# Expert stage begins on full token tiles after 24 of 32 are routed

**Profiler page.** How to read it: one execution, slowest core, us unless ns; L and a number is a source line. 1 busy time by engine, 2 the same in 40 slices (tenths; PEclk the granted TensorE clock), 3 DMA queues, 4 the chain that set the end, 5 groups by cost and what they waited for, 6 DMA issues and landing times.

```text
span 579.3 us, 12048 instructions
## 1 busy us (share of the span) xinstructions
PE 503.8 (87%) x3974; PEld 434.3 (75%) x3975; DVE 360.1 (62%) x931; ACT 255.4 (44%) x582; POOL 203.3 (35%) x232
## 2 busy tenths in 40 slices
PE   1568899999999999999997107999999899999983
PEld 0567688887777778888765107999999899999731
DVE  5462777767887788778876803555555555555444
ACT  3453455556666655665762103333333333333227
POOL 5426992000000570017364730333334444433400
PEclk9997799999999999999999657999999999999998
DMA  8900662000000010001011275888888678887096
GB/s 285 380 17 25 234 233 92 2 1 2 1 1 2 29 45 5 1 7 47 25 39 39 83 204 196 274 274 271 273 269 277 214 273 272 271 269 263 28 246 195
DMA packets 49292, 82.03 MB, mean 142 GB/s; under 512 B 5329, under 2 KB 34257, under 8 KB 44241
## 3 DMA queue, kind: packets, MB, share of 16 engines
q1 hardware_dynamic: 42736, 68.81, 36.7%
q0 software_dynamic: 4592, 9.62, 4.7%
q10 hardware_dynamic: 1904, 2.89, 1.4%
HBM read 60.11 MB, written 21.18 MB: 140 GB/s over the span
## 4 chain that ended last, share of the span: by engine, by line
PE 78%; DVE 5%; DMA 5%; ACT 3%; issue 3%; POOL 3%; SPq 2%; ACTq 0%; DVEq 0%; POOLq 0%
PE pD L1483 12%; PE pB L221 9%; PE pO L669 8%; PE pA L221 8%; PE pAT L648 7%; PE pO L679 5%; PE pG L1464 3%; PE pG L1465 3%; PE pU L1466 3%; PE pG L1466 3%; PE pU L1464 3%; PE pU L1465 3%; PE pAT L649 2%; POOL expert_rows L451 2%; PE pO L630 2%
## 5 line engine op out<-in xcount | busy, mean ns | idle before, releaser
L451 POOL DMA_INDIRECT expert_rows<-y_sb,slot_i x64 | 69.5, 1086 | 179.3 <-issue 121.4
L1590 POOL DMA_INDIRECT made_rows<-yt,to_i x78 | 75.4, 967 | 135.5 <-DVE yt L1564 122.8
L1546 DVE TENSOR_TENSOR hT<-pU,sg 128x512 f32<-128x512 f32 x78 | 53.8, 691 | 73.6 <-PE pU L1466 70.1
L1516 ACT ACTIVATE sg<-pG 128x512 f32<-128x512 f32 x78 | 46.6, 598 | 119.1 <-PE pG L1466 90.6
L1483 PE MATMUL pD<-w_sb,hT 128*128 x624 | 76.2, 275 | 2.4 <-DVE hT L1546 2.4
L1483 PEld LDWEIGHTS pD<-w_sb,hT 128*128 128x128 f32 x624 | 72.7, 192 | 2.8 <-issue 2.8
L1067 DVE TENSOR_TENSOR am<-pAT,causal 128x768 f32<-128x768 f32 x64 | 60.7, 948 | 18.6 <-PE pAT L649 18.5
L669 PE MATMUL pO<-am,vs 128*64 128x256 f32 (+1 forms) x512 | 55.7, 339 | 2.3 <-DVE am L1067 2.3
L648 PE MATMUL pAT<-qd,kd 64*128 64x256 f32 x256 | 45.9, 432 | 3.5 <-DVE x_sb L1008 1.8
L1464 PE MATMUL pG<-x_hi,wt 128*128 128x256 f32 x156 | 47.9, 307 | 0.0
L669 PEld LDWEIGHTS pO<-am,vs 128*64 128x64 f32 x512 | 31.1, 136 | 19.4 <-DVE am L1067 2.5
(11 more groups left out here) (236 smaller groups left out, 1216.6 us busy)
## 6 DMA issues: line engine op xcount, KB each, us to landing
wt<-expert_parts SPq DMA_DIRECT2D x39, 1024.0 KB, 5.3
xt<-expert_rows SPq DMA_DIRECT2D x39, 133.0 KB, 2.6
expert_parts<-high SPq DMA_DIRECT2D x16, 256.0 KB, 2.6
expert_parts<-w_lo SPq DMA_DIRECT2D x16, 256.0 KB, 2.4
made<-made_rows SPq DMA_DIRECT2D x16, 256.0 KB, 5.4
x_sb<-in_L_attn_x SPq DMA_DIRECT2D x4, 512.0 KB, 10.4
w_lo<-in_L_ffn_W ACTq DMA_DIRECT2D x1, 2048.0 KB, 13.2
w_lo<-in_L_ffn_W SPq DMA_DIRECT2D x1, 2048.0 KB, 10.9
```

Of the source, the lines that this page charges most:

```text
L451: nc.gpsimd.indirect_dma_start(out=rows_d[:, :], out_offset=bass.IndirectOffsetOnAxis(ap=slot_i[:, k, t:t + 1], axis=0), in_=y_sb[:, t, LO ...
L1546: nc.vector.tensor_tensor(hT[:, r % 2, 2 * a:2 * a + 2, :], pU[a][:], sg[:, a], ALU.mult).then_inc(t_hid, 1)
L1590: nc.gpsimd.indirect_dma_start(out=made_d[:, :], out_offset=bass.IndirectOffsetOnAxis(ap=to_i[:, r, n:n + 1], axis=0), in_=yt[:, r, n, :], ...
```

**Old kernel.**

- time, median of 3 runs: 579.25 us (575.9 to 581.14)
- profiled execution: time, span: 581.13 us, 579.3 us
- busy: PE, VectorE, ScalarE, GpSimd: 503.8, 360.1, 255.4, 203.3 us
- mean granted TensorE clock: 0.954 of full
- scatter of the tokens (line 451), 64 DMAs: 193.5 to 339.1 us, 967 ns of GpSimd each
- last DVE operation of the routing table (line 409): 334.4 us
- load of one slot's rows, 133 KB, median issue to landing: 2.6 us
- load of one slot's weights, 1 MB, median issue to landing: 5.3 us
- down products of slots 0 and 1 begin (line 1483): 358.26, 363.14 us
- 39 slots in the expert stage: all executed, whatever they hold

**Computes.**

```python
# x: (16, 256, 128); attention with 8 heads of 64; 8 experts of 128 -> 512 -> 128, two per token
def attn(x):
    xn = layernorm(x) * gamma + beta
    q, k, v = heads(xn @ Wq), heads(xn @ Wk), heads(xn @ Wv)
    alpha = sigmoid(heads(xn @ Wa + ba))
    k = k / max(norm(k), 1e-12)
    # over time t:  S = alpha_t[:, None] * S + k_t[:, None] * v_t[None, :];  o_t = q_t . S
    return out @ Wo + x

def ffn(x):                                   # 4096 tokens
    probs = softmax(x @ Wr.T)
    w, idx = top_k(probs, 2); w = w / w.sum()
    # for each token and each of its two experts e:
    #   out += w_e * ((silu(x @ W1[e]) * (x @ W3[e])) @ W2[e])
    return out

x = layernorm(x + attn(x))
x = layernorm(x + ffn(x))
```

**Change tried.** The table is built in two parts. The early part uses the counts after the first three groups (24 token tiles): every expert's completely filled blocks of 256 rows, up to 16 slots in all. It runs on VectorE between the operations of the last two batch rows. The other 23 slots are worked out on VectorE at the ends of slots 0, 1 and 2 of the expert stage, in three pieces, and SyncE waits for them, and for the scatter of the last two groups, before it loads slot 5. The padding behind each expert's count is gone; all of `expert_rows` (8 regions of 4352 rows, 532 bytes each, 18.5 MB) is filled with empty rows once, after the split expert weights are written, and the first scatter waits for that fill. The first loads of the expert stage wait for the end of the last batch row (`y_done`) and for the scatter of the first three groups; TensorE waits for the final count too. The check of the decay range is evaluated a little sooner. Cut to its core:

```diff
-    TABLE = 20
+    SAFE = 16
+    SAFE_GROUPS = 3
+    EARLY = 19
+    LATE = 18
         free = keep[:].rearrange("p g t -> p (g t)")
-        mine, work = (free[:, k * NSLOT * E:(k + 1) * NSLOT * E].rearrange("p (n e) -> p n e", e=E) for k in range(2))
-        full = free[:, 2 * NSLOT * E:2 * NSLOT * E + E * NFULL].rearrange("p (e n) -> p e n", e=E)
+        mine, work = (free[:, k * SAFE * E:(k + 1) * SAFE * E].rearrange("p (n e) -> p n e", e=E) for k in range(2))
+        full = free[:, 2 * SAFE * E:2 * SAFE * E + E * NFULL].rearrange("p (e n) -> p e n", e=E)
-        s_fill, s_pads, s_turn = sem("empty_rows_filled"), sem("empty_tiles_sent"), sem("pool_turn")
-        s_sent = sem("rows_sent")
+        s_spare, s_fill, s_turn = sem("spare_rows_filled"), sem("expert_regions_filled"), sem("pool_turn")
+        s_sent = [sem(f"rows_sent{q}") for q in range(NG)]
-        def empty_and_table(dve, total, again):
+        def count_rows(dve, total, again):
 
             dve.wait_ge(m_total, again + 1)
-            at_least(dve, s_pads, 16 * E * again)
-            nc.vector.tensor_scalar(pad_i[:], total, 0.0, float(NROWS - SLOT), ALU.max, ALU.min).then_inc(m_pad, 1)
-            done = [TABLE * again]
-
...
-            then(nc.vector.tensor_tensor(count[:], total, first_row[:], ALU.subtract))
...
-            then(nc.vector.tensor_scalar(slot_tab[:], slot_tab[:], float(EMPTY_ROW), None, ALU.add))
-            then(nc.vector.tensor_copy(row_i[:], slot_tab[:]))
+            nc.vector.tensor_tensor(count[:], total, first_row[:], ALU.subtract).then_inc(m_count, 1)
+
+        def in_slots(v, n):
+            return v.unsqueeze(1).to_broadcast([P, n, E])
+
+        class EarlyTable:
+
+
...
+            def counts(self, total, again):
+                self.dve.wait_ge(m_early_total, again + 1)
+                self.then(nc.vector.tensor_tensor(count[:], total, first_row[:], ALU.subtract))
+
+            def shares(self):
+                then = self.then
+                then(nc.vector.tensor_tensor(full[:], count[:].unsqueeze(2).to_broadcast([P, E, NFULL]),
+                                             tile_edge[:, 1:NFULL + 1].unsqueeze(1).to_broadcast([P, E, NFULL]), ALU.is_ge))
+                then(nc.vector.tensor_reduce(ntile[:], full[:], AXIS.X, ALU.add))
+                then(nc.vector.tensor_tensor_scan(tiles_to[:], ones8[:], ntile[:], 0.0, ALU.mult, ALU.add))
+                then(nc.vector.tensor_tensor(tiles_from[:], tiles_to[:], ntile[:], ALU.subtract))
+
+            def clipped(self):
+                then = self.then
+                then(nc.vector.tensor_scalar(tiles_to[:], tiles_to[:], float(SAFE), None, ALU.min))
+                then(nc.vector.tensor_scalar(tiles_from[:], tiles_from[:], float(SAFE), None, ALU.min))
+                then(nc.vector.tensor_tensor(taken[:], tiles_to[:], tiles_from[:], ALU.subtract))
+                then(nc.vector.scalar_tensor_tensor(base_row[:], tiles_from[:], -float(SLOT), first_row[:], ALU.mult, ALU.add))
+
+            def slots(self):
+                then = self.then
+                num = tile_no[:, 0:SAFE].unsqueeze(2).to_broadcast([P, SAFE, E])
+                then(nc.vector.tensor_tensor(mine[:], num, in_slots(tiles_from[:], SAFE), ALU.is_ge))
+                then(nc.vector.tensor_tensor(work[:], num, in_slots(tiles_to[:], SAFE), ALU.is_ge))
+                then(nc.vector.tensor_tensor(mine[:], mine[:], work[:], ALU.subtract))
+                then(nc.vector.tensor_tensor(work[:], mine[:], in_slots(expert_no[:], SAFE), ALU.mult))
+                then(nc.vector.tensor_reduce(slot_tab[:, 0:SAFE], work[:], AXIS.X, ALU.add))
+
+            def starts(self):
+                then = self.then
+                then(nc.vector.tensor_scalar(expert_key[:, 0:SAFE], slot_tab[:, 0:SAFE], float(E), None, ALU.subtract))
+                then(nc.vector.tensor_copy(expert_i[:, 0:SAFE], slot_tab[:, 0:SAFE]))
+                then(nc.vector.tensor_tensor(work[:], mine[:], in_slots(base_row[:], SAFE), ALU.mult))
+                then(nc.vector.tensor_reduce(slot_tab[:, 0:SAFE], work[:], AXIS.X, ALU.add))
+                then(nc.vector.tensor_tensor(row_i[:, 0:SAFE], slot_tab[:, 0:SAFE], tile_edge[:, 0:SAFE], ALU.add))
...
+
+        def add_up_early_tally(pe, total, again):
+            pe.wait_ge(m_tally, NG * again + SAFE_GROUPS)
+            nc.tensor.matmul(total, all_ones[:], tally[:], start=True, stop=True).then_inc(m_early_total, 1)
...
-                        in_=y_sb[:, t, LOG:LOG + ROW], in_offset=None).then_inc(s_sent, 16)
-
-        def send_empty(sp, again):
-            sp.wait_ge(m_pad, again + 1)
-            for e in range(E):
-                row = sp.value_load(pad_i[0:1, e:e + 1], min_val=0, max_val=NROWS - SLOT)
-                sp.dma_start(rows_d[bass.ds(row, SLOT), :].rearrange("(n p) c -> p n c", p=P), empty[:]).then_inc(s_pads, 16)
+                        in_=y_sb[:, t, LOG:LOG + ROW], in_offset=None).then_inc(s_sent[q % NG], 16)
+
+        def fill_expert(sp, e):
+            whole = rows_d[e * PART:(e + 1) * PART, :].rearrange("(m p n) c -> p m (n c)", p=P, n=2)
+            sp.dma_start(whole, empty[:].rearrange("p n c -> p (n c)").unsqueeze(1)
+                         .to_broadcast([P, PART // SLOT, 2 * ROW])).then_inc(s_fill, 16)
...
+                sync.wait_ge(s_const, CONSTS)
                 for n in range(2 * E):
                     e, k, whole = n // 2, n % 2, (w1_lo, w3_lo)[n % 2]
                     sync.wait_ge(s_split, 2 * n + 1)
                     sync.dma_start(parts_d[e, :, 2 * k, :], high[:, n % 2].bitcast(F32)).then_inc(s_high_sent[n % 2], 16)
                     sync.wait_ge(s_split, 2 * n + 2)
                     sync.dma_start(parts_d[e, :, 2 * k + 1, :], whole[:, e].bitcast(F32)).then_inc(s_parts, 16)
-                send_empty(sync, 0)
+                for e in range(E):
+                    fill_expert(sync, e)
...
+                    if i == EARLY_ROW:
+                        pe.wait_ge(o_copied, NP * i + 2)
+                        add_up_early_tally(pe, pR[:, 0:E], 0)
...
                     values(i, p, 3, more)
+                    if not more:
+                        pe.wait_ge(s_fl, 3)
+                        nc.tensor.matmul(pAT[0:1, 0, 0:1], flag_f[:, 0:1], ones_col[:], start=True, stop=True).then_inc(s_flag_sum, 1)
...
                 rows(step)
                 rank_rows(pe, NG - 1, pR)
-                nc.tensor.matmul(pO[0][0:1, 0:1], flag_f[:, 0:1], ones_col[:], start=True, stop=True).then_inc(s_flag_sum, 1)
                 add_up_tally(pe, pSS[:, 0, :], 0)
...
-                pool.wait_ge(s_fill, 16)
+                pool.wait_ge(s_spare, 16)
+                pool.wait_ge(s_fill, 16 * E)
                 for q in range(NG):
...
                     mask(i, 0)
+                    if not more:
+                        early.clipped()
...
+                    if i == EARLY_ROW:
+                        early.counts(pR[:, 0:E], 0)
+                    if not more:
+                        early.slots()
+                        early.starts()
...
+                    if i == EARLY_ROW:
+                        early.shares()
...
                 rows(step)
 
+                dve.wait_ge(s_flag_sum, 1)
+                nc.vector.tensor_copy(flag_i[0:1, :], pAT[0:1, 0, 0:1]).then_inc(s_flag, 1)
...
-                empty_and_table(dve, pSS[:, 0, :], 0)
+                count_rows(dve, pSS[:, 0, :], 0)
...
             AT_ONCE = 16
+            HEAD = 5
 
             def tiles(eng, step):
 
-                for j in range(4):
-                    step(j, j, 1)
-                with eng.Fori(0, (NSLOT - 4) // AT_ONCE) as q:
+                for j in range(HEAD):
+                    step(j, j % 4, j // 4 + 1)
+                eng.wait_ge(m_late, LATE)
+                if eng is nc.sync:
+                    for q in range(SAFE_GROUPS, NG):
+                        eng.wait_ge(s_sent[q], 16 * TOPK * size(q))
+                with eng.Fori(0, (NSLOT - HEAD) // AT_ONCE) as q:
                     for n in range(AT_ONCE):
-                        step(AT_ONCE * q + 4 + n, n % 4, AT_ONCE // 4 * q + 2 + n // 4)
...
             @block.sync
             def _(sp):
-                sp.wait_ge(m_table, TABLE)
+                sp.wait_ge(m_early, EARLY)
+                sp.wait_ge(y_done, B)
                 sp.wait_ge(s_parts, 16 * 2 * E)
                 for i in range(2):
                     sp.wait_ge(s_high_sent[i], 16 * E)
@@ -1431,10 +1507,11 @@
                     if isinstance(j, int) and j < 2:
                         if j == 0:
                             weights_of(0, 0)
+                            for q in range(SAFE_GROUPS):
+                                sp.wait_ge(s_sent[q], 16 * TOPK * size(q))
+                        rows_of(j, r)
+                        if j == 1:
                             weights_of(1, 1)
-                            sp.wait_ge(s_sent, 16 * TOPK * NTILES)
```

(121 more changed lines are left out.)

7 lines of the change are left out of this document (2 added, 5 removed).

**After the run.** Change in run time: -1.5%.

| | before | changed |
|---|---|---|
| median of 5 runs | 580.7 us (575.9 to 581.14) | 571.35 us (567.87 to 573.09) |
| ratio | 1 | 0.9852, 95% interval 0.9819 to 0.9884 |
| profiled execution: time, span | 581.13, 579.3 us | 567.87, 566.1 us |
| mean granted TensorE clock | 0.954 | 0.949 |

The kernel became 1.5% faster, 9.4 us between the medians. 563 us was forecast.

A forecast was written before the change was run, and what follows sets the result against it. The prediction took TensorE's idle chain between attention and experts as what to cut: 21 us off the path, less 5 us returned at slot 5, nets 16 us, giving 563 us, between 557 and 571.

The forecast's parts named there:

- Slot 0 begins near 328.5: Start of expert stage: slot 0 needs only three scattered groups, its weights and the final count; 21 us off the path.
- I charge 0.7 us: Last attention row: 2.8 us of early-table VectorE work, where VectorE idled 2.23 us, costs 0.7 us.
- A stall of 4.7 us, and 0.5 to 1 us more if the clock dips: Slot 5: loads wait for the late table, 6.1 us after slot 2, while TensorE arrives after 1.4 us.
- the fill: Under attention: 18.5 MB takes about 65 to 120 us from 97 us on, ending before group 1's scatter at about 258.
- The rival in which the fill pushes all scatters back: Fill below 100 GB/s ends past 285 us, scatters queue, slots start late: about 584 us; no separate chance given.

**Why the prediction was wrong.**

The prediction was 16 us won, 563 us; the change won 9.4 us between medians, 571.35 us, which is outside the range of 557 to 571. The way the gain was to come about is the one that was named, but one wait was missing from the sum (5.3 us) and two costs were too small (by 2.9 and 2.1 us). Small gains that nobody forecast, 2.3 us in all, hid a part of that: the two traces, compared behind the first attention row, are 8.1 us apart.

**The main cause of the gain.** In the kernel before, TensorE stood idle between attention and experts for the last scatter, the padding that landed 0.6 us ahead of it, and then the load of the first rows. In the changed kernel slot 0's transposes begin 13.9 us after the last attention row and not 30.5 us: 16.6 us won, which is more than the whole outcome. 8.1 us of it are left in the traces, because 3.6 us are lost ahead of it and 7.1 us behind it, with the 2.3 us of small differences the other way.

**"Slot 0 begins near 328.5", 8.6 us after the last row: wrong by 5.3 us.** The step took rows, weights and count for all that slot 0 needs. TensorE's own stream was left out: behind the last count it runs into a compare-and-branch around the second path for decays out of range, which took 5.98 us (325.41 to 331.39 us), while slot 0's rows had landed at 326.37. With that path and its branch left out, slot 0 began 8.71 us after the last row, close to the 8.6 us forecast, and the kernel took 565.74 us. The kernel before had the same branch, 4.2 us long, ahead of a wait that lasted 18 us longer; with the path left out there it took 577.52 us against 579.32, ratio 0.9968 (0.9936 to 1.0).
The Trainium skill, in Runtime: NRT & Kernel Launch, section Instruction fetch mechanics, says that "Branching breaks sequential prefetch" and that a taken branch to code outside the window that is held has to fetch it by DMA first. The traces agree: inside TensorE's branch one packet of 16 KB of instructions runs from 329.05 to 329.98 us and the branch ends 1.41 us behind it; in the kernel before the packet ends at 329.62 us and the branch 1.44 us behind it; and without the path there is no such packet between 312 and 337 us. What made the branch longer in the changed kernel lies ahead of the packet (3.64 us against 1.75). The loads of rows and weights ran there, at a DMA share of 1.01 over the branch against 0.43 in the kernel before; that they held the packet back was not tried. The Trainium skill, in Advanced Engine Details and Errata, section Control Flow Timing, has about 108 ns for a compare-and-branch; here it took 50 to 72 ns on four engines and 5980 ns on TensorE in the changed kernel, and the measurement decides.

**"I charge 0.7 us" for the early table in the last rows: 3.6 us.** The delay that the pieces themselves make was sized well: they lengthened TensorE's idle time by 0.20 us in row 14 and by 0.56 us in row 15. What was missed is TensorE's clock. In row 14 the count ahead of the last mask product (the product with the causal mask on VectorE, for which TensorE waits) lengthened an idle time of TensorE from 1.13 to 1.33 us, in row 15 the table lengthened another from 1.18 to 1.74 us, and in each the granted clock fell to half (1.2 GHz of 2.4) for 3.4 us. With the count behind the mask product row 14 took 16.2 us instead of 17.6; with the last five table operations also behind row 15's routing, row 15 took 13.2 us instead of 15.1. With those five moved alone row 15 still lost its clock (14.8 us), and with the count moved alone too (14.9 us). For row 14 the cause is shown: its clock fell in all four profiled executions with the count ahead of the mask product and in none of the four without. For row 15 it rests on one profiled execution with both moves, and the times of whole runs are too far apart to confirm it.

**"A stall of 4.7 us, and 0.5 to 1 us more if the clock dips" at slot 5: 7.1 us.** Slot 5's rows can only be loaded when the late part of the table is ready, and the forecast put the stall at 4.7 us for that. Its sum then took 5 us for stall and clock together, less than its own terms give (5.2 to 5.7). The wait itself was the forecast one, and a little shorter. From the end of TensorE's work in slot 2's turn (352.9 us) over the end of the table (355.36 us) to slot 5's transposes (358.57 us) it took 5.6 us where 6.1 were forecast, and TensorE stood idle for 4.2 of them. The mis-sized part is the clock: behind the wait it was at half for 6.8 us, slot 3's down products took 3.4 us instead of 1.8, and slots 3 and 4 together lost 2.9 us more than the idle time. This size varies: in two of the other four traces with this wait the clock was at half for 3.4 us only, and slots 3 and 4 lost some 6 us and not 7.1; no run shows why. With the whole late table ahead of slot 0, the slots followed each other at 4.88 us without a gap; slot 0 was then held up for 4.0 us, and the kernel took 568.72 us.

**What held:** the fill. 18.5 MB went in 63 us, at about 307 GB/s in between and a little under the 65 to 120 us forecast, under attention, with attention rows as long as without it (15.96 us), and were over 36 us ahead of the first scatter. The rival in which the fill pushes all scatters back did not come about. All 39 slots still ran, the others at 4.88 us but for the last two, which are shorter in every trace.

**Open:** the 1.6 us between slots 20 and 21 of the kernel before, which neither the changed kernel nor the kernel before without the second path had. It was won in the traces compared here and was not forecast.

**What to carry to other kernels.**

When a wait is taken away, look at what the engine executes inside it, not only at what it waits for: a branch is free only as long as the wait covers it (here 4.2 us of branch under a wait that lasted 18 us longer, then 5.98 us in the open), and a row with no releaser ("issue") in the new chain is the place to look. Small work put ahead of a matmul that TensorE already waits for can cost several times its own length when the clock falls behind it (0.2 us more of idle time, 1.4 us lost); put it behind the operation that TensorE waits for. And an idle stretch of an engine in a trace is not proven free: here VectorE could not start in it for 5.5 us.

**What the runs showed of the hardware.**

- TensorE's compare-and-branch over the second path took 4.2 us in the kernel before (DMA share 0.43) and 5.88 to 6.00 us in five executions of the changed kernel and its variants (1.01 in the one of the changed kernel). In all six it ended 1.41 to 1.44 us behind the end of a packet of 16 KB of instructions that ran inside it. On SyncE, ScalarE, VectorE and GpSimd the same branch took 50 to 72 ns.
- VectorE's branch is recorded with 72 ns, yet with work put right behind it, the first operation came 5.53 us later (329.21 to 334.75 us), 0.3 us after TensorE's branch was over. The views name no releaser for it. One packet of 8 KB of instructions ran in that time, from 332.87 to 333.18 us; whose it was the trace does not say, and what held VectorE stays open.
- The clock fell in row 14 behind an idle time of 1.33 us and not behind one of 1.13 us, in four and in four profiled executions. In row 15 it fell in all those in which it had fallen in row 14, once with an idle time of only 1.25 us; after a row 14 at full clock it fell with 1.74 us (one execution), and not with 1.25 us (one) or 1.18 us (two). So the idle time just ahead does not alone decide.
- Eight DMAs of 2.3 MB each, from on-chip memory to DRAM in pieces of 1064 bytes, ran at about 309 GB/s (100 to 147 us) under attention, and the attention rows took 15.96 us with them as without.
